# First layernorm of a transformer-like block: statistics of later token thirds moved ahead of weight-bound projections, casts of the last third on ScalarE

## The diff under test

The x loads of thirds 1 and 2 no longer wait for weight tiles 0 and 2; instead weight tiles 1 to 7 are issued as quarters of x land. ScalarE squares third 1 before its first eviction and third 2 before the evictions of third 1; it also makes the bf16 casts of the first 8 tiles of third 1 and of all 16 tiles of third 2 (`COPIED`), which VectorE made before. TensorE takes the statistics of third 1 right behind group (0, 0), ahead of groups (1, 0) and (2, 0), and those of third 2 ahead of weight tile 3. Groups (3, 0) and (3, 1) come after third 2's statistics, and the two groups of weight tile 6 move behind the early groups. The work as a whole is the same.

```diff
--- before.py
+++ after.py
@@ -29,6 +29,7 @@
 MAINW = [(max(a0 - PAD, 0), a1 - PAD) for (a0, a1) in AW]
 UW = [(57, 401), (401, 745), (745, 1088)]
 SW = 1031
+COPIED = (0, 8, 16)
 LNB = [(4, 5), (6, 7), (4, 5)]
 ZB = (4, 5, 6)
 STB = [(4, 5), (6, 7)]
@@ -44,11 +45,10 @@
 
 
 def inproj_groups():
-    early = [(0, 0), (1, 0), (2, 0), (3, 0)]
-    early += [(t, 1) for t in range(4)]
-    early += [(t, w) for t in (4, 5, 6) for w in (0, 1)]
+    early = [(t, w) for w in (0, 1) for t in range(3)]
+    early += [(t, w) for t in (3, 4, 5) for w in (0, 1)]
     early += [(t, 2) for t in range(4)]
-    late = [(t, w) for t in range(4, DT) for w in ((2,) if t < 7 else (0, 1, 2))]
+    late = [(t, w) for t in range(4, DT) for w in ((2,) if t < 6 else (0, 1, 2))]
     return early, late
 
 
@@ -325,7 +325,7 @@
     ring_in = [sem(f"ring_in{i}") for i in range(R)]
     wx_in = [sem(f"wx_in{i}") for i in range(6)]
     sig_exp, sig_vec = sem("sig_exp"), sem("sig_vec")
-    l1_cast, l1_sq, l1_stat = sem("l1_cast"), sem("l1_sq"), sem("l1_stat")
+    l1_cast, l1_copy, l1_sq, l1_stat = sem("l1_cast"), sem("l1_copy"), sem("l1_sq"), sem("l1_stat")
     l1_mean, l1_act, l1_var = sem("l1_mean"), sem("l1_act"), sem("l1_var")
     l1_pad, l1_sub, xn_vec = sem("l1_pad"), sem("l1_sub"), sem("xn_vec")
     inp_mm, xp_act = sem("inp_mm"), sem("xp_act")
@@ -382,10 +382,6 @@
     def sync_program(e):
         e.dma_start(out=XPAD, in_=d_xp).then_inc(xpad_in, 16)
         for w, (m0, m1) in enumerate(MAINW):
-            if w == 1:
-                ring_wait(e, 0)
-            if w == 2:
-                ring_wait(e, 2)
             for q in range(4):
                 e.dma_start(out=x_sb[:, 4 * q:4 * q + 4, m0:m1],
                             in_=x_dr[:, 4 * q:4 * q + 4, m0:m1]).then_inc(x_in[w][q], 16)
@@ -461,13 +457,14 @@
             e.dma_start(out=dst, in_=ring_src[n]).then_inc(ring_in[n % R], 16)
 
         e.wait_ge(x_in[0][2], 16)
-        for n in range(3):
+        ring_load(0)
+        e.wait_ge(x_in[1][0], 16)
+        ring_load(1)
+        e.wait_ge(x_in[1][2], 16)
+        ring_load(2)
+        e.wait_ge(x_in[2][1], 16)
+        for n in range(3, R):
             ring_load(n)
-        e.wait_ge(x_in[1][2], 16)
-        for n in range(3, 7):
-            ring_load(n)
-        e.wait_ge(x_in[2][2], 16)
-        ring_load(7)
         for t in range(DT):
             e.wait_ge(inp_mm, INP[(max(t, 3), 2)] + 1)
             ring_load(t + R)
@@ -531,6 +528,8 @@
                     e.wait_ge(x_in[w][j // 4], 16)
                 e.activation(out=XPj(j, m0 + PAD, a1), in_=Xj(j, m0, m1),
                              func=AF.Square).then_inc(l1_sq, 1)
+                if j < COPIED[w]:
+                    e.copy(out=XNj(j, m0 + PAD, a1), in_=Xj(j, m0, m1)).then_inc(l1_copy, 1)
 
         def ln1_rstd(w):
             a0, a1 = AW[w]
@@ -553,21 +552,19 @@
 
         ln1_squares(0)
         ln1_rstd(0)
+        ln1_squares(1)
         e.wait_ge(const_in, 80)
+        xp_evict(0, 0)
+        ln1_rstd(1)
+        xp_evict(1, 0)
+        xp_evict(2, 0)
+        ln1_squares(2)
         for t in range(3):
-            xp_evict(t, 0)
-        ln1_squares(1)
-        ln1_rstd(1)
-        xp_evict(3, 0)
-        for t in range(4):
             xp_evict(t, 1)
-        for t in (4, 5):
+        ln1_rstd(2)
+        for t in (3, 4, 5):
             xp_evict(t, 0)
             xp_evict(t, 1)
-        ln1_squares(2)
-        ln1_rstd(2)
-        xp_evict(6, 0)
-        xp_evict(6, 1)
         for t in range(4):
             xp_evict(t, 2)
         for k, (t, w) in enumerate(LATE):
@@ -789,7 +786,7 @@
             if w == 0:
                 e.wait_ge(xpad_in, 16)
                 e.tensor_copy(out=xn3[:, :, A0:PAD], in_=xpad3[:, :, A0:PAD]).then_inc(l1_cast, 1)
-            for j in range(DT):
+            for j in range(COPIED[w], DT):
                 if j % 4 == 0:
                     e.wait_ge(x_in[w][j // 4], 16)
                 e.tensor_copy(out=XNj(j, m0 + PAD, a1), in_=Xj(j, m0, m1)).then_inc(l1_cast, 1)
@@ -1299,7 +1296,10 @@
                 e.wait_ge(l1_var, 1)
                 e.wait_ge(l1_mean, 1)
             for j in range(DT):
-                e.wait_ge(l1_cast, 16 * w + j + 2)
+                if j < COPIED[w]:
+                    e.wait_ge(l1_copy, sum(COPIED[:w]) + j + 1)
+                else:
+                    e.wait_ge(l1_cast, 16 * w - sum(COPIED[:w + 1]) + j + 2)
                 e.matmul(pb[bs][:, 0:n], AVGB, XNj(j, a0, a1), start=j == 0, stop=j == DT - 1)
                 e.wait_ge(l1_sq, 16 * w + j + 2)
                 m = e.matmul(pb[bq][:, 0:n], AVGB, XPj(j, a0, a1), start=j == 0, stop=j == DT - 1)
@@ -1343,18 +1343,17 @@
 
         ln1_stats(0)
         in_proj_j([0], 0)
+        ln1_stats(1)
         in_proj_t(1, [0])
         in_proj_t(2, [0])
-        ln1_stats(1)
-        in_proj_t(3, [0])
-        in_proj_j([0, 1, 2, 3], 1)
+        in_proj_j([0, 1, 2], 1)
+        ln1_stats(2)
+        in_proj_t(3, [0, 1])
         in_proj_t(4, [0, 1])
         in_proj_t(5, [0, 1])
-        ln1_stats(2)
-        in_proj_t(6, [0, 1])
         in_proj_j([0, 1, 2, 3], 2)
         for t in range(4, DT):
-            in_proj_t(t, [2] if t < 7 else [0, 1, 2])
+            in_proj_t(t, [2] if t < 6 else [0, 1, 2])
 
         ring_wait(e, N_BW)
         for w, (a0, a1) in enumerate(AW):
```

## The computation

```python
x = x + layernorm(attn(layernorm(x)))          # x: (4, 2048, 2048) f32
x = x + layernorm(ffn(layernorm(x)))

def attn(x):                                   # EMBED 2048, STATE 16
    x_proj = x @ proj_in_w.T + proj_in_b
    delta = softplus(x_proj @ B_w.T)
    # scan over tokens: h = h*sigmoid(A) + x_t*d_t ; y_t = sum_s(h) @ C_w.T + D*x_t
    return y @ proj_out_w.T + proj_out_b + x

def ffn(x):                                    # 2048 -> 8192 -> 2048, int8 weights
    return ((silu((x @ w_gate) * s_gate) * ((x @ w_up) * s_up)) @ w_down) * s_down

def layernorm(x):
    return (x - mean(x)) / sqrt(var(x) + 1e-5)
```

## The kernel as it stood

| | us |
|---|---|
| time, median of 3 runs (lowest to highest) | 1626.78 (1625.35 to 1626.84) |
| the profiled execution's own time | 1624.3 |
| span of its slowest core | 1622.7 |
| spans of the 8 cores | 1603.4 to 1622.7 |
| TensorE matmul (PE) busy | 1546.7 (95%) |
| VectorE (DVE) busy | 994.9 (61%) |
| ScalarE (ACT) busy | 391.6 (24%) |
| chain that ended last: PE / DMA / DVE / ACT | 89% / 5% / 2% / 1% |

### One profiled run, no edit

How to read it: one execution, slowest core, us unless ns; L and a number is a source line. 1 busy time by engine, 2 the same in 40 slices (tenths; PEclk the granted TensorE clock), 3 DMA queues, 4 the chain that set the end, 5 groups by cost and what they waited for, 6 DMA issues and landing times.

```text
span 1622.7 us, 24199 instructions; the slowest of 8 cores (1603.4 to 1622.7 us)
## 1 busy us (share of the span) xinstructions
PE 1546.7 (95%) x7656; PEld 751.7 (46%) x7656; DVE 994.9 (61%) x1789; ACT 391.6 (24%) x696; POOL 145.2 (9%) x260
## 2 busy tenths in 40 slices
PE   4899999999999999999999999999999999999974
PEld 2456643444444444444444444444444444444663
DVE  5451254288655776556776777676777766664665
ACT  2333101143312222112222111222221122223331
POOL 1010000000111010010010010000100100101021
PEclk8999989999999999999999999999999999999988
DMA  8544214153633223453222478232247842236188
GB/s 226 108 79 81 51 28 64 27 182 121 211 137 130 79 80 124 160 182 104 79 97 86 130 264 255 104 105 79 78 133 251 261 134 79 94 103 208 52 151 149
DMA packets 81689, 205.45 MB, mean 127 GB/s; under 512 B 6160, under 2 KB 21904, under 8 KB 81568
## 3 DMA queue, kind: packets, MB, share of 16 engines
q0 software_dynamic: 40080, 133.78, 29.6%
q1 hardware_dynamic: 40624, 69.74, 13.6%
q10 hardware_dynamic: 864, 0.39, 0.1%
HBM read 124.78 MB, written 41.94 MB: 103 GB/s over the span
## 4 chain that ended last, share of the span: by engine, by line
PE 89%; DMA 5%; DVE 2%; issue 2%; ACT 1%; DVEq 0%; SPq 0%; ACTq 0%; POOLq 0%
PE pb L1523 60%; PE pb L1479 7%; PE pb L1339 6%; PE pb L1433 6%; PE pb L1588 5%; PE pb L1378 3%; DMA XNF<-y_part 2%; DMA XT<-xT 2%; DMA RING<-w_in_t 1%; PE pb L1327 1%; PE pb L1364 0%; PE pb L1416 0%; PE pb L1395 0%; DVE XP L892 0%; PE pb L1407 0%
## 5 line engine op out<-in xcount | busy, mean ns | idle before, releaser
L1523 PE MATMUL pb<-XF,GSUM 128*128 128x512 bf16 x1344 | 299.9, 379 | 1.8 <-DVE SN L1101 1.8
L1523 PE MATMUL pb<-FUS,GSUM 128*128 128x512 bf16 x960 | 212.1, 379 | 0.0
L1523 PE MATMUL pb<-XN,GSUM 128*128 128x512 bf16 x896 | 211.7, 379 | 0.1
L1523 PEld LDWEIGHTS pb<-XF,GSUM 128*128 128x128 bf16 x1344 | 131.4, 98 | 160.6 <-issue 2.3
L1523 PE MATMUL pb<-XF,RING 128*128 128x512 bf16 x896 | 203.2, 379 | 1.4 <-DVE FUS L989 1.4
L724 ACT COPY SN<-pb 128x512 f32<-128x512 f32 x80 | 46.9, 586 | 468.0 <-PE pb L1523 468.0
L1523 PEld LDWEIGHTS pb<-FUS,GSUM 128*128 128x128 bf16 x960 | 93.9, 98 | 113.3
L461 POOL DMA_DIRECT2D RING<-wgu_q x144 | 75.9, 532 | 746.5 <-PE pb L1523 295.2
L1523 PEld LDWEIGHTS pb<-XF,RING 128*128 128x128 bf16 x896 | 87.6, 98 | 107.3 <-issue 1.9
L1523 PEld LDWEIGHTS pb<-XN,GSUM 128*128 128x128 bf16 x896 | 87.6, 98 | 106.0 <-issue 0.5
L1479 PE MATMUL pb<-XN,RING 128*128 128x512 bf16 x512 | 112.5, 379 | 1.8 <-DVE FR L989 1.2
(11 more groups left out here) (162 smaller groups left out, 1853.0 us busy)
## 6 DMA issues: line engine op xcount, KB each, us to landing
RING<-wgu_q POOLq DMA_DIRECT2D x144, 512.0 KB, 4.3
RING<-wd_q POOLq DMA_DIRECT2D x56, 512.0 KB, 4.6
y_part<-XNF SPq DMA_DIRECT2D x24, 1024.0 KB, 5.9
XNF<-y_part SPq DMA_DIRECT2D x16, 1024.0 KB, 7.0
RING<-w_in_t POOLq DMA_DIRECT2D x16, 512.0 KB, 12.9
out_xT<-XT SPq DMA_DIRECT2D x16, 512.0 KB, 4.0
XT<-xT SPq DMA_DIRECT2D x8, 720.0 KB, 16.9
RING<-w_out_t POOLq DMA_DIRECT2D x10, 512.0 KB, 5.0
```

The lines of the kernel that those rows point to most:

```text
L1523: m = e.matmul(pb[bank][:, 0:512], wt[:, p * 128:(p + 1) * 128], rhs(u, f, p), start=start and p == 0, stop=stop and p == 7, skip_group_ch ...
```

## Timing with the edit

Change in run time: -0.59%.

The changed kernel takes 1615.92 us (median) against 1626.24 us for the kernel before in the same comparison. The ratio is 0.9941, with a 95% interval of 0.9924 to 0.9959: 0.6% faster, some 10 us. The profiled execution took 1615.48 us. Its slowest core was core 4, while it was core 0 before.

The account below looks back on a forecast made before the run. TensorE, 95% busy, was taken to bound the kernel. Gains of 2.6, 3.1, 1.7 and 2.9 us sum to 10.3; less 1.8 of waiting, 8.5 us off, forecast 1618 us (1613 to 1623 in 8 of 10 cases).

Parts of the forecast that it names:

- Third 1's statistics, 2.6 us: TensorE's statistics of third 1 took 7.55 us where like matmuls take 4.99; the 2.6 us lost would come back.
- The hole for weight tile 3, 3.1 us: TensorE's 3.10 us wait for weight tile 3, behind third 1's statistics, would go.
- a remote, larger mishap: Weight tiles 1 and 2 land late, TensorE stands over 10 us behind third 1's statistics, about 1631 us; slower: 0.06.
- The low clock behind that hole, 1.7 us: The 16 matmuls after the wait for weight tile 3 lost 1.7 us to a lower clock, which would be regained.
- Third 2's statistics, 2.9 us: TensorE's statistics of third 2, from 77.04 to 84.91 us, lost another 2.9 us, which would be regained.
- the step that the moved casts cost nothing: ScalarE's 32 passes of 0.4 us, 12.8 us, fit beside VectorE's normalization of third 1, so cost 0.
- The wait for VectorE's normalization of third 1, 1.8 us against: TensorE has 12.5 us of work behind third 1's statistics while normalization takes 14.3, so it waits about 1.8 us.
- the main line: Only holes near TensorE's start can pay, and their gain carries to the end, as later work is almost gapless.

## Afterwards

### Why the prediction was right, and which of its terms were not

**The main cause.** The kernel became 0.6% faster (ratio 0.9941, interval 0.9924 to 0.9959) because TensorE reaches the first late projection group, (4, 2), 9.2 us earlier by the median of the cores, at equal work (the two groups of weight tile 6, 4.8 us, are counted in on both sides), and nothing later takes this back: on the slowest cores 8.6 us of the 8.8 between the spans are there already. It takes both halves of the change. With the loads of the change alone, in the old order, the kernel was slower (ratio 1.0037, that start 6.0 us later), since TensorE then wants weight tile 2 before it lands (a hole of 6.2 us on the slowest core) and ScalarE's squares still stand behind that tile's eviction. With the new order alone, on the old loads, it was 0.2% faster (that start 2.5 us earlier), since x came late: on the slowest core third 1's statistics ended at 47.8 us, where the changed kernel has 40.5 to 44.4, and the second quarter of third 2 landed at 62.1 and kept its statistics until 72.3. Added, the two would be 3.5 us slower; together they are 9.2 us faster. Early x feeds statistics that now come first, and third 1's statistics stand in the time in which weight tile 2, now later, arrives. With third 2 put back to its old place, 5.1 of the 9.2 us remained (by the ratios, 0.24% of 0.59%), and TensorE waited for weight tile 3 on no core.

**The forecast time.** It was 1618 us with a range of 1613 to 1623; measured, 1615.9. The sum was 8.5 us off; the trace of the slowest cores gives 8.6, the medians of the times 10.3. The agreement is better than the terms were.

**Third 1's statistics, 2.6 us.** The forecast was that they lose 2.6 us to ScalarE's late squares and get them back. They took 7.55 us and now take 6.55 (33.98 to 40.53), so the piece by itself gave 1.0. The squares are ready, as was argued: no wait stands there any more, on any core. But a stretch of low clock lies here in both kernels, and it now falls on the statistics. The granted clock by stretches of the kernel before and, in the second block, of the changed kernel (length; busy time and count of PE, PEld, DVE, ACT, POOL; granted clock as a share of full speed; DMA share; GB/s):

```profile
34.00:39.00 5.00, 4.90 (x18) 2.57 (x19) 3.35 (x13) 0.56 (x1) 1.30 (x3) 0.52 1.03 302
...
49.00:56.00 7.00, 3.90 (x16) 2.09 (x16) 5.84 (x16) 1.82 (x4) 0.00 (x0) 0.76 1.00 204
```

```profile
34.00:37.30 3.30, 3.30 (x13) 1.73 (x13) 1.71 (x7) 2.77 (x8) 0.71 (x1) 0.52 1.05 304
...
43.00:56.00 13.00, 9.80 (x66) 6.31 (x66) 10.40 (x30) 7.72 (x20) 2.64 (x5) 1.00 1.02 197
```

Near 34 us both kernels run at 0.52 of full speed, the 1.2 GHz level. What TensorE did just before was thin in both: before the change it got normalized tiles two matmuls at a time, 5.25 us of work in the 8.5 us from 25.5 us on; after it, it stood 6.83 us, ran ten matmuls in a row at 0.54 and then three pairs, with waits between them, at 1.00. Before, two projection groups paid for the low level (6.82 us, where they now take 4.93 without the hole in them); now the statistics do (6.55 us, where third 2's took 4.88 with weight tile 2 issued earlier). So the 2.6 us did come back, but 1.6 of them went to the low clock, which left 1.9 us less in the groups. Taken together, statistics and groups went from 14.37 to 11.48 us without the hole in them, 2.9 off; that this is near the forecast 2.6 is luck. The Trainium skill (TensorE: Matmul & The Clock Gate, Part 1: The HAM clock gate) says that the throttled state is the default and that activity releases it; these rows agree, with 0.52 behind the thin stretch and 1.00 later. The low level is not bound to this place, though: in the profile with all casts on VectorE the same statistics took 4.87 us on core 1 at a granted clock of 1.00, behind a hole of 7.43 us, twelve matmuls in a row and two pairs. What decides between the two is open.

**The hole for weight tile 3, 3.1 us.** It went, as forecast, but a hole of 3.20 us for weight tile 2 opened on the slowest core, which the prediction had only as a remote, larger mishap. Over the cores, the hole for tile 3 was 1.9 to 6.3 us (median 4.1), and that for tile 2 is now 0 to 3.8 (median 1.1). Weight tile 0 is late now, too: on five cores the profile puts TensorE's wait ahead of the first group, 4.8 to 6.3 us, down to it, where before all cores waited 4.39 us for normalized tiles. This cost nothing that shows, as the last matmuls of that group still start right behind the last normalized pair on every core. With tile 2 issued one step earlier there was no hole for it on any core, and by the median the first late group started 2.2 us earlier still.

**The low clock behind that hole, 1.7 us.** Right on the slowest core: the granted clock from 49 to 56 us was 0.76, and from 43 to 56 us it is now 1.00. On two other cores the 16 matmuls behind the new hole take 4.22 us, much as they did behind the old one (4.23).

**Third 2's statistics, 2.9 us, and the step that the moved casts cost nothing.** The forecast was that ScalarE's squares and casts of third 2 (12.8 us) are done beside VectorE's normalization of third 1 (11.2 us), so that these statistics lose nothing more. This step failed. The statistics went from 7.87 to 6.75 us, 1.1 off. ScalarE now makes a square and a cast for each tile and is done after TensorE wants them. ScalarE of the changed kernel, core 4:

```profile
49.37 0.49 ACT L529 ACTIVATE XP<-XT 128x360 bf16<-128x360 f32 x1
49.77 0.48 ACT L532 CAST XN<-XT 128x360 bf16<-128x360 f32 x1
50.15 0.50 ACT L529 ACTIVATE XP<-XT 128x360 bf16<-128x360 f32 x1
...
61.55 0.48 ACT L532 CAST XN<-XT 128x360 bf16<-128x360 f32 x1
```

From square to square it is 0.78 us (49.37 to 50.15), 12.6 us for the third. These 12.6 us are a little longer than the normalization, and TensorE wants the last tile only near the end of the statistics; but they start only at 49.37 us, behind an eviction that waited for weight tile 2, so they end at 62.0, 6 us after TensorE was free for the statistics (55.98). VectorE meanwhile stood idle:

```profile
63.84 0.53 DVE L801 SCALAR_TENSOR_TENSOR L1V<-pb,L1V 128x360 f32<-128x360 f32 x1 [10.17 <-ACT L1V L540]
```

Either of two edits removed this. With weight tile 2 issued earlier and the casts still on ScalarE, these statistics took 4.88 us on all eight cores; so the passes do fit once that eviction is not late, and what the step missed is the late weight tile 2 ahead of them. With the casts back on VectorE and tile 2 issued as in the change, they took 4.88 us where x was there in time, but the kernel's time stayed the same (ratio 0.9934, interval 0.9909 to 0.9960). So the moved casts made this piece longer only together with the late tile 2; that they cost the kernel anything is not shown.

**The wait for VectorE's normalization of third 1, 1.8 us against.** It did not occur on the slowest core: 48 matmuls ran in 7.3 us without a gap, as VectorE ran ahead during the hole for tile 2. It was real, though hidden: where tile 2 came early, TensorE waited 1.2 us there. The term was also too large, as it took the second pair of the normalization, at 52.09 us, for the first. VectorE before the change, core 0:

```profile
50.13 0.97 DVE L821 TENSOR_TENSOR L1T<-XT,M 128x360 bf16<-128x360 f32 x2
...
61.38 0.60 DVE L827 TENSOR_TENSOR XN<-L1T,L1I 128x360 bf16<-128x360 bf16 x2
```

The last pair is done at 61.98, 13.0 us behind the statistics (49.01) and not 14.3.

**What the sum left out.** Before, TensorE waited for evictions 0.34, 0.80, 0.34 and 1.25 us in this part, 2.7 in all; now twice 0.34, 2 us less. With third 2 put back to its old place, waits for ScalarE of 0.50, 1.33 and 1.25 us were there.

So the main line held, holes near the start that are carried to the end, and the total held because the misses cancel, which is luck: on the slowest core 3.2 us of new hole and 1.8 us too many at third 2's statistics, against 1.8 us of pacing that did not come, the low clock that left two groups (1.9 us) and evictions (2 us) that the sum had not counted, with third 1's statistics 1.6 us short and a start 0.7 us earlier, which not all cores had.

### What to carry to other kernels

When the busiest engine runs slowly through a piece of work, look at what stands ahead of its inputs in the programs of the engines that make them: here ScalarE's squares stood behind evictions. A reorder of work and a reorder of loads have to be tried together, since each alone can show little or the wrong sign (+6.0 and -2.5 us here, -9.2 together). Of a removed wait, forecast the stretch and not the piece: here the cost of a low clock left two groups (1.9 us) and fell on the statistics that took their place (1.6 us). And follow a late load through what stands behind it: the hole for one weight tile (3.2 us) held an eviction, and that eviction held the squares of the next third (1.9 us more).

### What was not expected of the hardware

Holes of like length did not have like effects on the clock. On three cores of the changed kernel TensorE waited 3.0 to 3.8 us for weight tile 2; the 16 matmuls after it took 4.22 us on two of them (holes of 3.00 and 3.78) and 2.55 us, full speed, on the third (3.20). With third 2 put back to its old place, a hole of 2.59 us was followed by 3.94. The length of such a hole alone therefore did not tell, in these runs, whether the low level would follow it.
